# Router, statistics and down products at other places in TensorE's order

**Profile.** One profiled execution on the slowest core, in us unless ns is written; L12 is line 12 of the kernel. 1 busy time (PEld: TensorE's weight loads), 2 busy tenths in 40 slices (PEclk: granted clock), 3 DMA queues, 4 the chain that ended last, 5 costly groups with the idle time before them and its releaser, 6 DMA issues.

```text
span 729.2 us, 16047 instructions; the slowest of 8 cores (713.2 to 729.2 us)
## 1 busy us (share of the span) xinstructions
PE 670.9 (92%) x5778; PEld 451.4 (62%) x5778; DVE 326.0 (45%) x888; ACT 280.8 (39%) x482; POOL 241.0 (33%) x227
## 2 busy tenths in 40 slices
PE   5769899999999899999999788999999999997994
PEld 3455675765766666757666466675747575665561
DVE  5446667868767567676657743110101011214000
ACT  1472732635427227333240212333333334332432
POOL 1261502523336035122231243343334334330403
PEclk8898999999999899999999999999999999998998
DMA  9999999999999999999988938999999999995718
GB/s 196 215 193 196 185 153 110 163 153 122 176 122 143 160 108 138 130 101 157 103 129 96 165 91 255 319 225 273 210 288 210 278 225 263 244 252 149 112 22 131
DMA packets 49285, 126.90 MB, mean 174 GB/s; under 512 B 7584, under 2 KB 7968, under 8 KB 49200
## 3 DMA queue, kind: packets, MB, share of 16 engines
q0 software_dynamic: 30064, 68.22, 65.7%
q1 hardware_dynamic: 18704, 56.75, 28.8%
q10 hardware_dynamic: 432, 0.82, 0.3%
HBM read 132.70 MB, written 58.11 MB: 262 GB/s over the span
## 4 chain that ended last, share of the span: by engine, by line
PE 75%; DMA 7%; ACT 6%; issue 5%; DVE 4%; SPq 1%; POOL 1%; another core or an unknown queue 0%; DVEq 0%; POOLq 0%; ACTq 0%
PE P L731 14%; PE P L695 14%; PE P L747 13%; PE P L651 7%; PE P L707 7%; PE P L536 6%; DMA stage<-wl 5%; PE P L718 2%; DMA wk_st<-wkT 2%; PE P L757 2%; PE P L640 1%; PE P L566 1%; ACT x2T L1139 1%; PE P L590 1%; ACT sq L1105 1%
## 5 line engine op out<-in xcount | busy, mean ns | idle before, releaser
L731 PE MATMUL P<-xst,ew 128*128 128x288 bf16 x1024 | 134.8, 288 | 7.0 <-DVE xst L1034 7.0
L695 PE MATMUL P<-x2T,wgu_sb 128*128 128x256 bf16 x1024 | 121.9, 279 | 3.4 <-issue 2.8
L731 PEld LDWEIGHTS P<-xst,ew 128*128 128x128 bf16 x1024 | 98.4, 99 | 34.5 <-issue 10.3
L695 PEld LDWEIGHTS P<-x2T,wgu_sb 128*128 128x128 bf16 x1024 | 100.2, 100 | 21.0 <-issue 6.2
L747 PE MATMUL P<-ew,hT 128*128 128x512 bf16 x512 | 111.8, 379 | 0.0
L1034 DVE COPY xst<-P 128x1024 bf16<-128x1024 bf16 (+1 forms) x40 | 25.3, 637 | 164.5 <-PE P L718 144.6
L1164 ACT ACTIVATE hT<-P 128x288 bf16<-128x288 f32 x128 | 52.4, 411 | 103.9 <-PE P L731 96.2
L1283 POOL DMA_INDIRECT out<-yb,meta x32 | 50.9, 1590 | 114.1 <-ACT yb L1175 106.9
L1233 POOL TENSOR_TENSOR rstd<-gtmp,mhalf 128x16 bf16<-128x16 f32 x16 | 46.8, 2927 | 125.2 <-DVE gtmp L858 125.2
L747 PEld LDWEIGHTS P<-ew,hT 128*128 128x128 bf16 x512 | 49.9, 98 | 59.0
L1175 ACT ACTIVATE yb<-P,meta 128x512 f32<-128x512 f32 x64 | 44.0, 687 | 69.2 <-PE P L747 69.2
(11 more groups left out here) (139 smaller groups left out, 844.5 us busy)
## 6 DMA issues: line engine op xcount, KB each, us to landing
wbd<-we POOLq DMA_DIRECT2D x48, 512.0 KB
ew<-wbd SPq DMA_DIRECT2D x48, 512.0 KB
xr<-x SPq DMA_DIRECT2D x16, 512.0 KB, 16.6
out<-xr SPq DMA_DIRECT2D x16, 512.0 KB, 21.0
stage<-wl SPq DMA_DIRECT2D x16, 512.0 KB
wgu_sb<-wgu POOLq DMA_DIRECT2D x1, 4096.0 KB, 60.5
x2rd<-x SPq DMA_DIRECT2D x16, 256.0 KB
ew<-we POOLq DMA_DIRECT2D x2, 2048.0 KB, 29.1
```

The costliest lines, as they stand in the source:

```text
L695: mm = e.matmul(bank[:, GT * j:GT * j + GT], wgu[:, 2048 * k + col:2048 * k + col + 128], x2T[g % 2][:, GT * k:GT * k + GT], start=(k == 0 ...
L731: mm = e.matmul(bank[:, 0:HC], ew[e_ % 3][:, 1024 * k + 128 * f_:1024 * k + 128 * f_ + 128], xst[e_ % 2][:, CAP * k + HC * c:CAP * k + HC ...
```

**Starting point.**

- time, median of 3: 726.66 us
- the profiled execution, slowest core: 729.2 us (cores 713.2 to 729.2)
- TensorE matmul busy: 670.9 us, 92%
- VectorE busy: 326.0 us, 45%
- ScalarE busy: 280.8 us, 39%
- GpSimd busy: 241.0 us, 33%
- chain that ended last: TensorE, DMA, ScalarE, issue, VectorE: 75%, 7%, 6%, 5%, 4%
- mean granted TensorE clock, slowest core: 0.970

**Reference program.**

```python
# layer 0, x = x + attn(layernorm(x))
q, k, v = per_head(x, wq), per_head(x, wk), per_head(x, wv)
scores = einsum('bsnd,btnd->bnst', q, k) * D[None]       # D: gamma ** (s - t), causal
ret = einsum('bnst,btnd->bsnd', scores, v)
norm = (ret - mean) / sqrt(var + 1e-05)                  # per head: "gnst", the statistics
gate = x @ w1
out = (gate * sigmoid(gate) + norm) @ w2                 # "om"
# then x = x + ffn(layernorm(x))
logits = x @ router_w                                    # "rt", the router
probs = softmax(logits); topw, topi = top_k(probs, 2)    # "first" ... "rows"
h = silu(einsum('nd,edf->nef', x, w1)); ye = einsum('nef,efd->ned', h, w2)
routed = einsum('ne,ned->nd', combine, ye)               # "l1", "l2"
gu = x @ shared_gate_up                                  # "gu"
shared = sigmoid(x @ shared_gate_w) * ((silu(gu[:, :F]) * gu[:, F:]) @ shared_down)   # "dn", "dadd"
```

**Patch.** In the table, the statistics product of a group's first tile goes from 0.505 to 0.55, the router product of a group's second tile from 1.051 to 1.185, and the first step of the routing, which needs it, from 0.052 to 0.19. In a stage this puts the router product behind the last query product, a value product and a score product of the next group, and the statistics product behind the last gate-up step. In the last stage of the table the last down product goes from 0.988 to 1.045. In the turn, four down products and their additions stand at other places. The work itself is the same.

```diff
 AT = {
...
-    "t1": (..., 0.447, 0.471, 0.505, 0.597,
+    "t1": (..., 0.447, 0.471, 0.55, 0.597,
...
-           1.04, 1.051),
+           1.04, 1.185),
     "b": (0.214, 0.315, 0.345, 0.505, 0.682, 0.86, 0.89, 0.988),
-    "r": (0.052, 0.199, 0.287, ...),
+    "b7": (0.214, 0.315, 0.345, 0.505, 0.682, 0.86, 0.89, 1.045),
+    "r": (0.19, 0.199, 0.287, ...),
...
-            put(s, "b", [[("gu", s - 2, m)] for m in range(4)]
+            put(s, "b" if s + 1 < NG else "b7", [[("gu", s - 2, m)] for m in range(4)]
                 + [down_steps(s - 2, i, h) for i in range(2) for h in range(2)])
...
-             st20, om11, ln20, st21, gu6[3], tr20, ln21, k6, rt0, tr21, p6, ("dn", 6, 0, 0), o6, v6,
-             ("dadd", 6, 0, 0), rt1, *s6, f7, c7, d7, ("dn", 6, 0, 1), ("dn", 6, 1, 0), w7, n7, k7, p7,
-             o7, v7, *s7, ("lists",), ("dn", 6, 1, 1), ("dadd", 6, 0, 1), ("dadd", 6, 1, 0), ("dadd", 6, 1, 1)]
+             st20, om11, ln20, st21, gu6[3], tr20, ln21, k6, ("dn", 6, 0, 0), rt0, tr21, p6, ("dn", 6, 0, 1),
+             o6, v6, ("dadd", 6, 0, 0), rt1, *s6, ("dadd", 6, 0, 1), f7, c7, d7, ("dn", 6, 1, 0), ("dn", 6, 1, 1),
+             w7, n7, k7, p7, o7, v7, *s7, ("lists",), ("dadd", 6, 1, 0), ("dadd", 6, 1, 1)]
```

**Forecast.** The prediction took TensorE's fixed list of steps, stopped by products too close behind their operands, to bound the attention half. Terms 3.3 + 0.6 + 0.6 + 1.0 = 5.5 us gained; forecast 721.3 us, range 718.3 to 725.0.

**Effect.** Run time stayed within half a per cent, down by 0.42%.

The kernel after the change is faster: the ratio of its time to that of before is 0.9958, 95% interval 0.9939 to 0.9977, which is 3.05 us of 726.66 (1.7 to 4.4). Its median over 19 runs is 725.53 us, that of before 728.5 us over its 19 runs on the same chip; all ratios leave out the slow runs, in most of which one die ran at a lower clock, and the medians hold them. The forecast was 721.3 us, 5.4 us less than before, with a range of 718.3 to 725.0 (its terms add up to 5.5 us). The direction was right, the size was not.

The account below looks back on a forecast made before the run.

Parts of the forecast that it names:

- the statistics product behind a gate-up step: Attention stages: the statistics product's wait for ScalarE's squares goes, except 2.0 us in the opening; 3.3 us gained.
- The router product in the stages: Six attention stages: the router's wait becomes a score wait, gate-up starts only about 0.1 us sooner; 0.6 us gained.
- The last stage: Last attention stage: a down product moves into the router's 1.4 us wait, transposes wait for rows; 0.6 us net gained.
- The turn: Turn: a down product fills the 1.35 us router wait, gate-up starts 1 to 1.7 us sooner; 1.0 us taken.
- The experts are paced by TensorE and start that much sooner: Experts behind the attention half: paced by TensorE, they start sooner by the summed gain of 5.5 us.
- The strongest rival: Six stages: later routing holds ScalarE's queue, each loses more than the 0.5 us gained; about 729; slower had 0.05.

**Why the prediction was wrong in size and right in direction.**

- **What the change earned.** The main cause of the 3 us is one move, the statistics product behind a gate-up step. Moved alone it took a stage from 47.92 to 47.37 us on all eight cores, and six stages from 288.5 to 285.1 us, 3.4 us. The forecast had 3.3 us for this term, as the sum of the waits for ScalarE's squares less the one in the opening. This step was right for the stages. That the gain also reaches the kernel's end is argued from the whole change, whose six stages are 2.5 us shorter on the same chip; the kernel with this move alone ran on another chip only, and its time was not lower.

- **The router product in the stages** was forecast to bring 0.6 us, 0.1 in each of six stages, on the ground that its wait of 1.0 us would become a wait of the score product for a query copy that ScalarE makes after the copy of the transposes. That much came true: with this product moved alone, the router's 1.0 us was gone and a score wait of 1.0 us stood in its place, and gate-up started 3.26 us after the stage's first query product in place of 3.29. The step that failed is what the forecast put at nothing: the routing steps that move along. They now stand in VectorE's order behind its first score masks, so its second masks end up to 0.9 us later (12.76 us into the stage in place of 11.87), and the third gate-up block waits for these. With the move alone six stages took 0.6 us more (289.1 against 288.5): -0.6 us in place of +0.6, two thirds of it in one stage, where that block starts at 12.91 us in place of 12.48. The kernel in which ScalarE makes both query copies before that of the transposes shows that VectorE sets this limit. Its gate-up started 0.5 us sooner, the third gate-up block at the same 12.54 us as without the exchange, and the stage stayed at 47.42 us; only in two of six stretches, where the masks were early enough, did it gain the 0.5 us. The Trainium skill, page "Perfetto Trace Analysis", section "Tensor Engine Instruction (MATMUL, LD_WEIGHTS)", says that the queues of ScalarE, VectorE and GpSimd are strictly first in, first out. The trace agrees: ScalarE's copy of the transposes (1.02 us) stood ahead of the query copy that was needed, and VectorE's routing steps ahead of the masks.

- **The last stage** was forecast at 0.6 us, for a down product moved in front of the router product. The transposes before it were foreseen to wait; they wait 1.7 us for their rows, longer than the router's 1.4 us wait that was filled. The stretch is 48.47 us with the whole change and 48.21 us with the statistics product alone, so the rest of the change costs 0.3 us here. This step failed too.

  In the kernel after, core 1, that stage's waits of TensorE are these:

```profile
PE P L662 <- ACT x L1132: 1.7, 1, 1.7
PE P L567 <- ACT qt L1087: 1.0, 1, 1.0
```

- **The turn** was forecast at 1.0 us: a down product fills the last router wait, gate-up starts 1 to 1.7 us sooner, and the routing count's own wait stays. The last part failed: the count waited 0.8 to 1.7 us for VectorE on most cores before and 2.9 us after, since VectorE now waits 1.06 us for the first router product behind its down product, and has one addition more ahead of the last routing. The stretch to gate-up fell from 32.87 to 31.80 us on the shortest cores, but the old turn ran there at a granted clock of 0.95 and the new one at 1.00. With the old turn at 1.00, seen on cores of two other kernels, the stretch takes 32.1 us, and up to the next down products 47.90 us against 47.71 with the new turn: 0.2 us. The dip of the clock moved with the wait. In four kernels with the old turn all 32 cores had 1.00 in the gate-up behind the count, in four with the new one 19 of 32 had 0.92 or less, for some 16.7 us in place of 15.8. What looks like a gain of 0.8 us on the median core (49.45 to 48.62) is for the most part such clock, and luck as far as one execution can tell: other kernels with the old turn had 48.5 us.

- **The sum.** By these measurements: 2.5 us of the stages (3.4 less 0.6 less 0.3) and 0.2 us of the turn at one clock, 0.8 by the medians; 2.7 to 3.3 us in all, beside the 3.05 us (1.7 to 4.4) of the timed runs. The forecast of 5.5 us was 2.4 us more than that. 1.2 us of it are the router's term in the six stages (0.6 forecast, 0.6 lost), 0.9 us the last stage (0.6 forecast, 0.3 lost), and the turn the rest and more. The time is that of the slowest core, and other waits choose it as well: the stretch from the seventh to the eighth expert, 33.68 us undisturbed, was up to 7.1 us longer on four of eight cores before and up to 5.2 us longer on two after, in one execution each, which is too few to say whether the change bears on it.

- **"The experts are paced by TensorE and start that much sooner"** was a step of the forecast too, and it can hold only where the gathered rows are in time. On the chip of the result two of eight cores waited 3.7 and 4.1 us for them after the change (one waited 0.9 us before it). On another chip, where the kernel before takes 746.8 us, TensorE waited 10.8 to 19.9 us for the rows over the eight cores with the statistics product moved alone, and neither the statistics product alone (ratio 1.0042, 0.9999 to 1.0085) nor the turn alone (0.9992, 0.9960 to 1.0025) measurably shortened the time. That the late rows took the gain is not shown, as the kernel before was not traced there. With eight of 48 weight conversions left out of the queue that also carries the row numbers and the rows, the kernel before took 1.3% less and the wait was at most 0.4 us. The Trainium skill, page "DMA: Bandwidth & Descriptors", section "Two DMAs through the same engine are not ordered", says that descriptors of one queue on one engine start in order. That fits the row numbers, whose scatters landed after 18.4 us at the turn with all conversions in the queue and after 3.5 us with fewer (medians, on two slow chips); it was 6.9 us with all conversions on the chip of the result. Whether the one kernel with the statistics product alone is truly slower there is open; its interval touches no difference.

- **The strongest rival** was that the later routing step would hold ScalarE's queue and cost each stage more than it gained, for 729 us. It did not come true: routing and router together cost 0.6 us in six stages. It had the right step and the wrong engine: the moved routing held VectorE's order, and at 0.1 us a stage, not at more than 0.5.

**What to carry to other kernels.**

A wait in a list of waits is worth its length only if nothing else ends just behind it. Before a product is moved off its wait, look up which of the next products needs the same copying engine, and count only the time until that one can start. Then follow what moves along with it on the other engines, up to the next product that waits for them: here VectorE's routing steps pushed its masks back by 0.9 us, and even a gate-up that started 0.5 us sooner had lost it 9 us later. The statistics product had nothing of the kind behind it, and its whole 0.5 us became a shorter stage; the router product's 1.0 us became nothing. And before two stretches are compared, look at the granted clock of each: the shortest core of before had 0.95 and made a gain of 0.2 us look like 1.0. And when TensorE gets ahead, ask what the next phase waits for besides it: a queue of bulk transfers may set the hour at which rows or weights are there, whatever TensorE does.

**What the runs showed of the hardware.**

- The same kernel took 728.5, 746.8 and 746.4 us on three chips, while undisturbed stages had 47.92 us on all three, in kernels whose stages are those of before. For the first of the slower chips the difference is seen where TensorE waits for DMA: the median core's stretch from the last down products to the row transposes was 6.9 us on the first chip, before and after, and 15 to 20 us there in the four kernels with parts or all of the change.
- The first expert took 34.55 us on some cores and about 36.2 us on others with the same instructions. In two cores of the kernel after, the granted clock of the stretch was 1.00 for the short one and 0.95 for the long one. This is how the view of windows shows them, core 0 and then core 1; the columns are the window, its length, busy time of TensorE, weight loads, VectorE, ScalarE and GpSimd, the granted clock, the DMA share and GB/s:

```profile
432.90:467.40 34.50, 34.50 (x264) 22.13 (x264) 4.30 (x7) 12.06 (x24) 12.28 (x12) 1.00 1.00 320
```

```profile
438.80:475.00 36.20, 36.19 (x264) 23.08 (x264) 4.31 (x7) 12.07 (x24) 12.26 (x12) 0.95 0.97 288
```

  Three of eight cores had the long form before and six after, in one execution each, and with eight conversions left out six before and seven after. That is 1.7 us on a core, as much as half the gain, and too few executions to say whether the change brings it about.
- TensorE's granted clock fell behind a wait: with a wait of 2.6 to 3.5 us just before it, the last group's gate-up had 0.84 to 0.92 on 19 of the 32 cores with the new turn. With the old turn, where that wait was at most 1.7 us, it had 1.00 on all 32. In the kernel after the same work took 16.7 us at 0.90 and 15.8 us at 1.00.
